# A graph layer on Trainium2: the first three batches multiplied with the unscaled A^T + I, X scaled in its place

## The diff under test

`A_T` gets the identity added tile by tile as it lands, and is split as it is into `A_hi` and `A_lo`. Batches 0, 1 and 2 are multiplied with these; for them X is scaled by `dinv` in pieces of 128x128 (one factor per partition). From batch 3 on the scaled `Ah_hi` and `Ah_lo` are used as before, made while batches 0 to 2 run. The transposes and the sums over them give way to fp32 products with a column of ones. The powers of R are fp32 in the head, one product each in place of three, as is the first centred group, and are split later; the preparation of P and G starts one batch later and ends in the same batch. The low half of X of batches 0 to 2 is all VectorE's.

```diff
@@ -300,11 +313,11 @@
         SPLIT_PAIRS = range(1, PAIRS - 1)
-        F_FROM, PN_FROM, PT_FROM = 4, 4, 5
-        G_SHARES = {7: 6, 8: 6, 9: 6, 10: 6, 11: 6, 12: 3, 13: 3}
-        G_ADDS = {8: (0,), 9: (1,), 10: (2,), 11: (3,), 12: (4, 5), 13: (6, 7)}
+        F_FROM, PN_FROM, PT_FROM = 5, 5, 6
+        G_SHARES = {8: 6, 9: 6, 10: 6, 11: 6, 12: 6, 13: 6}
+        G_ADDS = {9: (0,), 10: (1,), 11: (2,), 12: (3, 4), 13: (5, 6, 7)}
...
-            for t in range(T):
+            def add_eye(t):
                 diag = A_T[:, t, t * P:(t + 1) * P]
-                pool.wait_ge(colsum_ready, t + 1)
-                pool.wait_ge(A_tr, t + 1)
-                if t == T - 1:
-                    pool.tensor_tensor(X_lo[:, 0], x_tile(0), X_hi[:, 0].bitcast(F32), ALU.subtract).wait_op(
-                        X0_hi_ready, 1, GE).then_inc(X0_split, 1)
-                pool.tensor_tensor(diag, diag, ident[:], ALU.add).then_inc(eye_added, 1)
+                return pool.tensor_tensor(diag, diag, ident[:], ALU.add).then_inc(eye_added, 1)
+            for t in range(T - 1):
+                add_eye(t).wait_op(adj_t_in[t], 16, GE)
+            for t in range(1, T - 1):
+                pool.tensor_tensor(A_lo[:, t], A_T[:, t], A_hi[:, t].bitcast(F32), ALU.subtract).wait_op(
+                    A_hi_ready, t + 1, GE).then_inc(A_lo_ready, 1)
+            pool.wait_ge(A_summed, T)
+            add_eye(T - 1).wait_op(rowsum_ready, T, GE)
...
-            for b in range(B - 2):
-                if b == 0:
-                    pool.wait_ge(agg_split, 1)
+            for b in range(RAW - 2, B - 2):
                 x_low(b + 2)
-                if b == 0:
+                if b == 2:
                     pool.wait_ge(Ah_ready, T)
+                    pool.tensor_tensor(R_lo[:, 1:5], R_pow[:, 1:5], R_hi[:, 1:5].bitcast(F32), ALU.subtract).wait_op(
+                        R_hi_ready, 1, GE).then_inc(R_split, 1)
                     pool.wait_ge(c_row_ready, 1)
                     pt_scale(0)
-                elif b == 1:
...
+            def x_high_scaled(b, pieces, ready):
+                for k in pieces:
+                    piece = act.activation(X_hi[:, b % 2, k * D:(k + 1) * D], x_piece(b, k), ACT.Copy,
+                                           scale=dinv[:, k:k + 1]).then_inc(ready, 1)
+                    if k == pieces[0]:
+                        piece.wait_op(*x_arrived(b), GE)
+            def ah_high(tiles):
+                for t in tiles:
+                    act.activation(Ah_hi[:, t], A_T[:, t], ACT.Copy, scale=dinv[:, t:t + 1]).then_inc(Ah_hi_ready, 1)
...
+                act.activation(sum_junk[:, t], A_T[:, t], ACT.Copy, accum_out=cs[:, t:t + 1]).wait_op(
+                    *((adj_t_in[t], 16) if t == T - 1 else (eye_added, t + 1)), GE).then_inc(rowsum_ready, 1)
             act.activation(sd, deg, ACT.Sqrt).wait_op(deg_ready, 1, GE).then_inc(sd_ready, 1)
             act.wait_ge(dinv_ready, 1)
-            for t in range(1, T):
-                act.activation(Ah_hi[:, t], A_T[:, t], ACT.Copy, scale=dinv[:, t:t + 1]).wait_op(
-                    eye_added, t + 1, GE).then_inc(Ah_hi_ready, 1)
-            x_high(1)
+            x_high_scaled(0, range(1, T), X0_hi_ready)
+            act.activation(A_hi[:, T - 1], A_T[:, T - 1], ACT.Copy).wait_op(eye_added, T, GE).then_inc(A3_hi_ready, 1)
+            x_high_scaled(1, range(T), X1_hi_ready)
             act.activation(dinv_row[:], bank[5], ACT.Copy).wait_op(dinv_row_mm, 1, GE).then_inc(dinv_row_ready, 1)
             act.activation(W1_hi[:], w1_raw, ACT.Copy).wait_op(weights_in, 16, GE).then_inc(W1_hi_ready, 1)
-            g_store(0)
+            ah_high(range(0, 1))
...
             for b in range(B):
-                if b + 2 < B:
+                if RAW <= b + 2 < B:
                     x_high(b + 2)
                 if b < B - 1:
                     agg_high(b)
+                if b == 0:
+                    act.wait_ge(agg_done, 1)
+                    x_high_scaled(2, range(T), X2_hi_ready)
+                    ah_high(range(1, 2))
                 if b == 1:
-                    center_weight()
+                    ah_high(range(2, T))
+                    act.activation(c_row[:], bank[4], ACT.Copy).wait_op(c_row_mm, 1, GE).then_inc(c_row_ready, 1)
                 if b >= 1:
                     for f in range(FH):
...
+                if b == 2:
+                    act.activation(R_hi[:, 1:5], R_pow[:, 1:5], ACT.Copy).wait_op(R_ready, 3, GE).then_inc(R_hi_ready, 1)
+                    center_weight()
+                if b == F_FROM - 1:
+                    act.wait_ge(R_split, 2)
+                    g_store(0)
...
+                dve.tensor_scalar(R_pow[:, a:z], src, scale, None, ALU.mult).then_inc(R_ready, 1)
+            def split_last_powers():
+                a, z = POWERS[3]
+                src = R_BANKS[3][:, 0:(z - a) * D].rearrange("p (m d) -> p m d", d=D)
+                dve.tensor_copy(R_hi[:, a:z], src).wait_op(R_mm, 4, GE).then_inc(R_last_hi, 1)
+                dve.tensor_tensor(R_lo[:, a:z], src, R_hi[:, a:z].bitcast(F32), ALU.subtract).wait_op(
+                    R_last_hi, 1, GE).then_inc(R_split, 1)
...
-            row_sums(0)
+            def a_high(t):
+                dve.tensor_copy(A_hi[:, t], A_T[:, t]).wait_op(eye_added, t + 1, GE).then_inc(A_hi_ready, 1)
+            def a_low(t, hi, ready):
+                dve.tensor_tensor(A_lo[:, t], A_T[:, t], A_hi[:, t].bitcast(F32), ALU.subtract).wait_op(
+                    *hi, GE).then_inc(ready, 1)
+            a_high(0)
             r_powers(2)
-            for part in range(1, T):
-                n = row_sums(part)
-            dve.wait_ge(colsum_ready, T)
-            dve.reduce_sum(deg, deg_parts.rearrange("p part u -> p u part"), AX.X).wait_op(
-                dve_link, n, GE).then_inc(deg_ready, 1)
+            a_low(0, (A_hi_ready, 1), A0_lo_ready)
+            a_high(1)
+            a_high(2)
+            n = linked(dve.reduce_sum(deg_parts[:, 0], bank[2][:, 0:(T - 1) * T].rearrange("p (t u) -> p u t", u=T),
+                                      AX.X).wait_op(A_summed, T - 1, GE))
+            n = linked(dve.tensor_tensor(deg_parts[:, 1], deg_parts[:, 0], eye_less_diag, ALU.add).wait_op(
+                dve_link, n, GE))
+            dve.wait_ge(A_summed, T)
+            n = linked(dve.tensor_tensor(deg_parts[:, 2], colsum_cols(T - 1), deg_parts[:, 1], ALU.add).wait_op(
+                dve_link, n, GE))
+            dve.wait_ge(rowsum_ready, T)
+            dve.tensor_tensor(deg, deg_parts[:, 2], cs, ALU.add).wait_op(dve_link, n, GE).then_inc(deg_ready, 1)
             dve.reciprocal(dinv, sd).wait_op(sd_ready, 1, GE).then_inc(dinv_ready, 1)
-            dve.wait_ge(eye_added, 1)
-            dve.tensor_scalar(Ah_hi[:, 0], A_T[:, 0], dinv[:, 0:1], None, ALU.mult).wait_op(
-                dinv_ready, 1, GE).then_inc(Ah0_hi_ready, 1)
+            dve.wait_ge(*x_arrived(0))
+            dve.tensor_scalar(X_hi[:, 0, 0:D], x_piece(0, 0), dinv[:, 0:1], None, ALU.mult).wait_op(
+                dinv_ready, 1, GE).then_inc(X0_first_hi, 1)
+            def x_low_scaled(b, k, hi, ready):
+                dve.scalar_tensor_tensor(out=X_lo[:, b % 2, k * D:(k + 1) * D], in0=x_piece(b, k),
+                                         scalar=dinv[:, k:k + 1], in1=X_hi[:, b % 2, k * D:(k + 1) * D].bitcast(F32),
...
             def ah_low(t):
                 dve.scalar_tensor_tensor(out=Ah_lo[:, t], in0=A_T[:, t], scalar=dinv[:, t:t + 1],
                                          in1=Ah_hi[:, t].bitcast(F32), op0=ALU.mult, op1=ALU.subtract).wait_op(
-                                             *(Ah_hi_ready, t) if t else (Ah0_hi_ready, 1), GE).then_inc(Ah_ready, 1)
-            for t in range(T):
-                ah_low(t)
-            dve.tensor_tensor(X_lo[:, 1], x_tile(1), X_hi[:, 1].bitcast(F32), ALU.subtract).wait_op(
-                X_hi_ready, 1, GE).then_inc(X1_split, 1)
+                                             Ah_hi_ready, t + 1, GE).then_inc(Ah_ready, 1)
+            for k in range(T):
+                x_low_scaled(0, k, (X0_hi_ready, k) if k else (X0_first_hi, 1), X0_split)
+            a_low(T - 1, (A3_hi_ready, 1), A3_lo_ready)
+            for k in range(2):
+                x_low_scaled(1, k, (X1_hi_ready, k + 1), X1_split)
...
             for b in range(B - 1):
                 agg_scale(b)
                 if b == 0:
+                    for k in range(2, T):
+                        x_low_scaled(1, k, (X1_hi_ready, k + 1), X1_split)
                     split_w1()
+                if b == 1:
+                    ah_low(0)
+                    for k in range(T):
+                        x_low_scaled(2, k, (X2_hi_ready, k + 1), X2_split)
                 if b >= 2:
                     z_stats(b - 2, 1)
                 agg_low(b)
+                if b == 1:
+                    ah_low(1)
                 if b >= 1:
                     z_stats(b - 1, 0)
```

(173 more changed lines are left out.)

73 lines of the change are left out of this document (17 added, 56 removed).

## What the kernel has to compute

```python
# x (16, 512, 128), adj (512, 512), W1 (256, 128), W2 (128, 256)
def gnn0(x, A):
    A_norm = A + eye(n)
    deg = sum(A_norm, 0) + sum(A_norm, 1) - diagonal(A_norm)
    dinv = rsqrt(deg)
    A_hat = A_norm * dinv[:, None] * dinv[None, :]
    agg = einsum('nm,bmd->bnd', A_hat, x).reshape(-1, d)
    h = relu(batchnorm(agg @ W1.T + b1, g1, be1))      # over all rows
    return batchnorm(h @ W2.T + b2, g2, be2)

def gnn1(x, A):                                        # 8 Euler steps
    h, alph = x @ fc_in_w.T + fc_in_b, sigmoid(alpha_train)[:, None]
    w_eff = w * clip(d, 0, 1) @ w.T
    for _ in range(8):
        ax = einsum('nm,bmd->bnd', A, h)
        h = h + 1/8 * (alph * 0.5 * (ax - h) + h @ w_eff - h + x)
    return h

x = layernorm(x + gnn0(x, adj))
return layernorm(x + gnn1(x, adj))
```

## Where the time went without the edit

| | us |
|---|---|
| median of three runs | 167.15 (167.11 to 167.16) |
| profiled execution, its time | 167.46 |
| its span on the slowest core (all cores) | 165.8 (164.7 to 165.8) |
| TensorE busy | 156.7 (94%) |
| VectorE busy | 113.1 (68%) |
| ScalarE busy | 106.9 (64%) |
| GpSimd busy | 64.2 (39%) |

### Its profile

The page is one execution under the profiler, slowest core; times in us unless marked ns, Lnnn a source line. Parts: engine busy times, 40 slices in busy tenths (PEclk is TensorE's granted clock), DMA queues, the critical chain, the costliest instruction groups (busy, mean ns, idle before and its releaser), DMA issues.

```text
span 165.8 us, 2465 instructions; the slowest of 8 cores (164.7 to 165.8 us)
## 1 busy us (share of the span) xinstructions
PE 156.7 (94%) x796; PEld 128.4 (77%) x796; DVE 113.1 (68%) x238; ACT 106.9 (64%) x228; POOL 64.2 (39%) x65
## 2 busy tenths in 40 slices
PE   3989999999999999999999999999999999999960
PEld 2868888888888888887766566688789899999950
DVE  2599789975959698788899999889861313301372
ACT  5769799899788888654599999625751213302061
POOL 6160796969999987945100000603300000000000
PEclk9999999999999999999999999999999999999997
DMA  3979832122223000000000000000000000000013
GB/s 36 285 164 277 237 117 63 65 63 63 68 82 110 0 2 0 0 4 0 0 0 0 0 0 4 0 2 0 0 0 4 0 0 0 4 0 0 0 36 95
DMA packets 4044, 7.38 MB, mean 44 GB/s; under 512 B 448, under 2 KB 1216, under 8 KB 3904
## 3 DMA queue, kind: packets, MB, share of 16 engines
q1 hardware_dynamic: 3888, 7.15, 15.5%
q10 hardware_dynamic: 144, 0.07, 0.1%
HBM read 6.69 MB, written 0.52 MB: 44 GB/s over the span
## 4 chain that ended last, share of the span: by engine, by line
PE 90%; DVE 5%; issue 1%; POOL 1%; ACT 1%; DVEq 0%; POOLq 0%
PE banks L1014 48%; PE banks L1080 8%; PE banks L1081 8%; PE banks L1084 8%; PE banks L1192 6%; PE banks L1046 3%; PE banks L1201 2%; PE banks L1238 1%; PE banks L1240 1%; PE banks L1244 1%; PE banks L1097 1%; DVE st_y L990 1%; PE banks L1041 1%; DVE small L717 1%; PE banks L1035 1%
## 5 line engine op out<-in xcount | busy, mean ns | idle before, releaser
L1080 PE MATMUL banks<-Ah_hi,X_hi 128*128 128x512 f32 x56 | 21.8, 390 | 0.0
L1081 PE MATMUL banks<-Ah_lo,X_hi 128*128 128x512 f32 x56 | 21.8, 390 | 0.0
L762 DVE TENSOR_TENSOR ag_lo<-ag,ag_hi 128x512 fp32r<-128x512 f32 x15 | 18.5, 1231 | 4.7 <-ACT ag_hi L490 3.7
L364 POOL TENSOR_TENSOR X_lo<-X_ring,X_hi 128x512 fp32r<-128x512 f32 x12 | 17.4, 1449 | 7.6 <-DVE ag_lo L762 6.2
L766 DVE BATCH_NORM_STATS2 st<-zT 128x6 f32<-128x512 f32 x28 | 19.0, 682 | 0.2 <-ACT zT L497 0.2
L497 ACT ACTIVATE zT<-banks 128x512 f32<-128x512 f32 x32 | 17.5, 594 | 2.5 <-DVE st L776 2.4
L581 ACT ACTIVATE zT<-zT,small 128x1024 f32<-128x1024 f32 (+1 forms) x18 | 18.5, 1086 | 0.4 <-DVE small L813 0.4
L758 DVE TENSOR_TENSOR ag<-banks,dinv_row 128x512 f32<-128x512 f32 x16 | 11.0, 688 | 7.8 <-PE banks L1084 7.3
L968 DVE TENSOR_TENSOR V_lo<-banks,V_hi 128x256 fp32r<-128x256 f32 x12 | 4.7, 423 | 15.6 <-ACT V_hi L655 15.6
L1084 PE MATMUL banks<-Ah_hi,X_lo 128*128 128x512 f32 x56 | 15.0, 389 | 0.0
L655 ACT ACTIVATE V_hi<-banks 128x256 fp32r<-128x256 f32 x12 | 4.4, 385 | 16.1 <-PE banks L1014 16.1
(11 more groups left out here) (216 smaller groups left out, 421.3 us busy)
## 6 DMA issues: line engine op xcount, KB each, us to landing
X_ring<-x SPq DMA_DIRECT2D x14, 256.0 KB, 2.9
A_T<-adj_t SPq DMA_DIRECT2D x4, 256.0 KB, 5.0
A_n<-adj SPq DMA_DIRECT2D x1, 1024.0 KB, 9.1
X_own<-x SPq DMA_DIRECT2D x2, 256.0 KB, 3.9
out<-y_out SPq DMA_DIRECT2D x3, 128.0 KB, 2.5
raw<-weights SPq DMA_DIRECT2D x1, 320.0 KB, 4.7
vec<-vectors SPq DMA_DIRECT2D x1, 73.5 KB, 2.0
out<-y_out ACTq DMA_DIRECT2D x1, 64.0 KB, 2.5
```

Source lines behind the costliest of these rows:

```text
L364: pool.tensor_tensor(X_lo[:, b % 2], x_tile(b), X_hi[:, b % 2].bitcast(F32), ALU.subtract).wait_op(X_hi_ready, b, GE).then_inc(X_split, 1)
L762: dve.tensor_tensor(ag_lo[:, b % 2], ag_32[:, b % 2], ag_hi[:, b % 2].bitcast(F32), ALU.subtract).wait_op(ag_hi_ready, b + 1, GE).then_inc ...
L1080: pe.matmul(bank[b % 2], X_hi[:, b % 2, k], Ah_hi[:, t], start=t == 0, stop=False)
L1081: pe.matmul(bank[b % 2], X_hi[:, b % 2, k], Ah_lo[:, t], start=False, stop=False)
```

## On the chip

The edit cost 7.7% of the run time.

The change made the kernel slower: 180.11 us (median, 179.49 to 181.05) against 167.13 us of the kernel before in the same rounds, a ratio of 1.0774 with a 95% interval of 1.0741 to 1.0806. That is 13 us, where a third of a microsecond was forecast (167.5 us, at most 168.5).

The account below looks back on a forecast made before the run. TensorE's unresting aggregation stream was taken as the bound, moved by its start and by VectorE and ScalarE feeding it: 167.15 us - 0.4 (earlier start) + 0.8 (stalls) = about 167.5 us, range 166.2 to 168.5.

Parts of the forecast that it names:

- The price of the column sums: In the head on TensorE: four fp32 products with ones per tile cost at least the 0.60 us of four transposes.
- The start: First aggregation product on TensorE: near 11.4 us in place of 11.84, a gain of 0.4 us, 0.8 at best.
- two fp32 products of 512 columns: TensorE work added in the head, for last powers and first centred ones: 0.86 us each, 1.72 for one batch's two.
- The last sums: End of the column sums in the head: near 10.1 us, where the reductions over transposed tiles ended at 10.58.
- one product and four additions: In the head: these were to stand in for the reductions over the transposed tiles; no separate time was given.
- The feed behind the head: VectorE and ScalarE feeding TensorE: about 4.3 us more work between 17 and 30 us, VectorE about 2.5 us behind.
- the sum of 0.8 us of stalls: TensorE waits at batches 2 and 3: 0.8 us in all, after part of the backlog is made up.
- the backlog that the prediction described: VectorE between 17 and 30 us: about 2.5 us behind, against a slack of 0.9 us at batch 3's lower half.
- The split of the scaled A^T: VectorE work moved from before the stream is under way to behind batch 0: 2.74 us.
- four pieces of X: VectorE work joining behind batch 0: six or more X pieces were expected, of some 0.3 us each.
- The later split of P and the sums of G: Preparation moved later: it should still fit; no cost was put on it.

## Review

### Why the prediction was wrong

**The main cause.** The change sums the columns of the adjacency matrix with fp32 products of one column of ones, where the kernel before transposed the tiles on TensorE and summed them on VectorE. These one-column products keep TensorE at the lower of its two levels (1.2 GHz), or it drops there among them, while it looks busy. In the profiled execution of the changed kernel five of eight cores run the whole head at that level: 128x512 products of the first batch come every 0.43 us in place of 0.23, and the first of them starts at 19.14 us on the slowest core where it had been 11.84. Three runs show the cause and agree on its size: with the transposes put back the ratio to the kernel before falls from 1.0774 to 1.0406; with the products with ones kept but 128 columns wide it falls to 1.0404; and with the one-column products as the only change to the kernel before it rises from 1 to 1.0363. That is about 6 of the 13 us.

**The price of the column sums.** This is the step that failed. The prediction took the four products of a tile at "at least the 0.60 us of four transposes", from rows of the upper level, and charged nothing for a change of the level. They take 0.95 us at the upper level and 1.71 at the lower; and above all, the level itself hung on what ran in the head. With transposes there, all eight cores had reached the upper level by about 8 us and kept it; the prediction counted the transposes as cost only.

The Trainium skill, page "TensorE: Matmul & The Clock Gate", section "What's actually happening", says that the throttled state is the default and that activity releases it. The runs agree that TensorE starts at the lower level (the first wake products come every 0.43 us on every core), and show that being busy in the profile was not enough to leave it or to keep the upper one: in the changed kernel core 5 was busy 14.90 of 14.90 us from 6.5 us on and stayed at the lower level; with the one-column products as the only change to the kernel before, core 2 was busy 3.00 of 3.00 us at the upper level from 6 us on and was at the lower one by 9.4 us. The same page of the Trainium skill, in "Part 4: PE-mode transpose", says that transposes don't count as busy in the same way. Here heads with transposes, with wake products and matrix powers between them, reached and kept the upper level on all eight cores, so in this mixture the transposes did not stand in its way.

**The start.** The first product "near 11.4 us" would not have been met even at the upper level: core 2 started at 12.72. The prediction saw that the head would fill up and sized it too small: TensorE was busy 11.06 us ahead of the first product, against 8.52 in the kernel before, with two fp32 products of 512 columns at 1.10 us each, where 0.86 had been put, and four tiles' sums at 0.95. The last sums, put near 10.1 us, ended at 11.28, and the inverse roots and the first product follow from them. What stood in on VectorE for the sums over the transposed tiles was one reduction and three additions, 0.16 to 0.25 us each, and not one product and four additions; that did not set the start.

**The feed behind the head.** That the work moved behind batch 0 would make VectorE late and TensorE wait was right, but the sum of 0.8 us of stalls was far too small and the reason only part of it. On core 2, at the upper level, TensorE's recorded waits were 0.54, 2.17 and 0.66 us at the hidden layers of batches 2, 3 and 4, and the span lost about 5 us behind the first product. The first of these waits is the backlog that the prediction described: VectorE scaled batch 2's aggregate 3.2 us after TensorE had finished it, where a backlog of 2.5 us had been put, and the moved work was larger than its terms. The split of the scaled A^T took 3.6 us in place of 2.74, and four pieces of X 2.18 us, where 0.3 us had been put for one. The second was not the amount of work alone: VectorE stood idle 1.54 us for a tile of ScalarE's, the high half of the second layer's weight, while batch 3's aggregate, finished at 26.6 us, waited in its queue behind this split and those of the last powers of R until 32.61. With these steps moved one batch later, that wait fell from 2.20 to 0.43 us and 1.7 us reached the end; together with the transposes back the kernel took 172.70 us, a ratio of 1.0301. Counting only each engine's total, the prediction missed what stood ahead of what.

**What held.** The later split of P and the sums of G did fit: from 50 us on TensorE was busy without a gap until the last layers, as before.

**What stays open.** Of the 13 us, about 6 are the one-column products and about 1.8 the order of the two splits. About 3% (5 us) remains with both losses undone. It lies in the later first product (14.07 us against 11.84) and in further waits at the hidden layers of batches 2 and 3; how it divides among the fp32 powers, the early split of A^T and the two queues was not tried. Why single columns do this to the level, and from which width on it doesn't happen, no run shows.

### What to carry to other kernels

In a stretch where TensorE's level is not yet secure, a product with one moving column is not free because it is short: here it cost the clock of what came behind it, on the slowest core up to 21.5 us. Look at every core, and compare the duration of one known product across the head, not busy shares. When work is moved into a steady loop, write down for each in-order queue what stands ahead of the operation that the next engine waits for: here a queue that itself waited 1.54 us held back a finished aggregate for 6 us.

### What the runs showed of the hardware

- A head at TensorE's lower level can show a granted clock of 1.00: on core 5 of the changed kernel the 512-column wake product at 5.93 us took 0.77 us, against 0.48 at the upper level. Falls are recorded: 0.50 in a window that lies wholly behind one.
- Cores that run the same program can part: in the profiled execution of the changed kernel three of eight cores reached the upper level by 6.3 us and five not before 19.9 us, although the products up to 6 us started within 0.7 us of each other on all cores.
- With two more wake products, which filled a pause of TensorE ahead of the first power, all eight cores were up by about 7.3 us in the profiled execution, and three were back at the lower level by 10.3 us: an early rise is no guarantee.
- At the upper level eight passes of one column with new weights take 0.95 us and eight of 128 columns 1.05 us: in so narrow products the further columns cost little.
